# A post-norm decoder on one core: another order of the shared steps around an expert dispatch, a full-height last product in its tiles, and spare products on TensorE

### What does this kernel compute?

```
x = _layernorm(x + _L2_attn_ref(x, ...), axis=-1)                        # layer 6: rotary attention, 16 heads
x = _layernorm(x + _L2_xattn_ref(8, 128, 256, w, u, x, ctx), axis=-1)    # layer 7: weighted key-value recurrence
x = _layernorm(x + _L2_ffn_ref(x, Wg, W1, W2, W3, W1s, W2s, W3s), axis=-1)   # layer 8: experts
```

```
shared = jax.nn.silu(x @ W1s.T) * (x @ W3s.T) @ W2s.T
logits = x @ Wg.T
probs = jax.nn.softmax(logits.astype(jnp.float32), axis=-1)
topk_w, sel = jax.lax.top_k(probs, TOP_K)
h = jax.nn.silu(jnp.einsum('td,efd->etf', x, W1)) * jnp.einsum('td,efd->etf', x, W3)
routed = jnp.einsum('etf,edf->td', h * combine.T[:, :, None], W2)
return (shared + routed)
```

### What was edited?

1. Layer 8's tiles: `pe_down`'s second product takes all 128 rows of `aR` and of the weights instead of 48. `aR` is set to zero once; only its first 48 rows are written later, so the other 80 add nothing.
2. The shared steps are written as loops (`pe_shared`, `act_shared`) in which the gate of step t+2 stands between the turn and the down of step t. Before, the gate of t+1 stood ahead of the turn of t.
3. In the tails of layers 6 and 7, `pe_turn_out(7)` and `dve_add_out(7)` stand before the first shared turn and product; block 7 is turned into bank 0; `pool_divide(7)` stands before a scatter, both last `pool_rstd` stand before the scatters of block 3; and ranks and totals of the last blocks (`pe_visit(7)`, `pe_totals`, `dve_visit(7)`, `dve_slots(6)`, `dve_slots(7)`) stand ahead of the shared steps 2 to 11.
4. Spare products (`pe_spare`: mask products whose result nobody reads) on TensorE: 2 ahead of the mask product in each of steps 24 to 31 of layer 6, and 10, 8, 8, 5 and 3 in the tail.

```diff
+            def pe_shared(self, e, begin, end):
+                for t in range(begin, end):
+                    self.pe_shared_turn(e, t)
+                    if t + 2 < end:
+                        self.pe_shared_gate(e, t + 2)
+                    self.pe_shared_down(e, t)
...
                 e.mm(o, self.aL[i % 2], WL[:, bass.ds(at + 704, 256)], True, False)
-                e.mm(o, self.aR[i % 2][0:48, :], WL[0:48, bass.ds(at + 960, 256)], False, True).then_inc(T.down.sem, 1)
+                e.mm(o, self.aR[i % 2], WL[:, bass.ds(at + 960, 256)], False, True).then_inc(T.down.sem, 1)
...
             def pe(self, e):
                 T = self.T
-                for t in range(SOON8, FRONT8):
-                    if t + 1 < FRONT8:
-                        self.pe_shared_gate(e, t + 1)
-                    if t == SOON8:
-                        self.pe_visit(e, 7)
-                        self.pe_totals(e)
-                    self.pe_shared_turn(e, t)
-                    self.pe_shared_down(e, t)
+                self.pe_shared(e, 2, FRONT8)
...
                 e.wait_ge(*T.acopied.at(TILES8))
                 self.pe_shared_gate(e, FRONT8)
+                self.pe_shared_gate(e, FRONT8 + 1)
                 e.wait_ge(*T.ycopied.at(TILES8))
-                for t in range(FRONT8, 16):
...
+                self.pe_shared(e, FRONT8, 16)
...
                 self.dve_own(e)
+                for a in self.aR:
+                    e.e.memset(a, 0.0)
...
+            def act_shared(self, e, begin, end):
+                for t in range(begin, end):
+                    self.act_shared_copy(e, t)
+                    if t + 2 < end:
+                        self.act_shared_silu(e, t + 2)
+                    if t % 2:
+                        self.act_shared_out(e, t // 2)
...
                         e.wait_ge(*T.exped.at(i - 1))
+                        if i >= 24:
+                            self.pe_spare(e, k, 2)
                         e.mm(k, identb, cbc("mc"), True, False)
...
+            def pe_spare(self, e, bank, n):
+
+                for _ in range(n):
+                    e.mm(bank, identb, cbc("mc"), True, True)
...
                 eight.dve_choose(e, 4)
                 wkv.dve_add_out(e, 6)
+                wkv.dve_add_out(e, 7)
                 eight.dve_shared_prod(e, 0)
-                wkv.dve_add_out(e, 7)
...
-                return banks[1 if b < 4 else 3]
+                return banks[1 if b < 4 else 3 if b < 7 else 0]
```

More of the change, by code:

```diff
@@ L69 @@
 SHARED8 = 2176
-SOON8 = 4
 FRONT8 = 12
@@ L3332, in dve @@
             def dve(self, e):
[L3333 to L3337, removed]
+                self.dve_shared_prod(e, 3)
+                self.dve_table(e)
+                self.dve_shared_prod(e, 4)
+                self.dve_less(e)
+                for t in range(5, FRONT8):
                     self.dve_shared_prod(e, t)
[L3339 to L3342, removed]
                 self.dve_own(e)
+                for a in self.aR:
+                    e.e.memset(a, 0.0)
                 for s in range(TILES8 + 1):
@@ L3405, in act_copy_y @@
                 e.e.copy(self.yg[i % 2], banks[5][:, 256 * (i % 2):256 * (i % 2 + 1)]).then_inc(T.ycopied.sem, 1)
[L3407 to L3414, removed]
+            def act_shared(self, e, begin, end):
[5 more added lines that the diff above has]
+                        self.act_shared_out(e, t // 2)
             def act(self, e):
                 T, l = self.T, self.l
[L3418 to L3421, removed]
+                self.act_shared(e, 2, FRONT8)
                 e.wait_ge(*T.lessmax.at(1))
@@ L3441, in act @@
                 self.act_shared_silu(e, FRONT8)
-                for t in range(FRONT8 + 1, 17):
-                    self.act_behind(e, t)
+                self.act_shared_silu(e, FRONT8 + 1)
+                self.act_shared(e, FRONT8, 16)
                 for b in range(4):
@@ L3652, in pe_tail @@
                 self.pe_out(e, 7)
+                self.pe_spare(e, banks[6], 10)
                 e.wait_ge(*wkv.T.decayarg.at(7))
@@ L3655, in pe_tail @@
                 wkv.pe_turn_out(e, 5)
+                e.wait_ge(*N[l].added.at(8))
+                self.pe_spare(e, banks[1], 8)
                 e.wait_ge(*wkv.T.decayarg.at(8))
@@ L3779, in dve_tail @@
                 wkv.dve_add_out(e, 6)
+                wkv.dve_add_out(e, 7)
                 eight.dve_shared_prod(e, 0)
-                wkv.dve_add_out(e, 7)
+                dve_norm(e, l + 1, 6)
+                eight.dve_shared_prod(e, 1)
+                dve_norm(e, l + 1, 7)
                 eight.dve_visit(e, 5)
-                dve_norm(e, l + 1, 6)
                 eight.dve_choose(e, 5)
-                dve_norm(e, l + 1, 7)
                 eight.dve_slots(e, 4)
-                eight.dve_shared_prod(e, 1)
                 eight.dve_visit(e, 6)
@@ L3792, in dve_tail @@
                 eight.dve_shared_prod(e, 2)
-                eight.dve_shared_prod(e, 3)
+                eight.dve_visit(e, 7)
+                eight.dve_slots(e, 6)
+                eight.dve_slots(e, 7)
             def act(self, e):
@@ L3839, in act_tail @@
                 act_copy_state(e, l + 1, 4)
-                eight.act_behind(e, 0)
+                eight.act_shared_silu(e, 0)
+                eight.act_shared_silu(e, 1)
                 act_copy_state(e, l + 1, 5)
-                eight.act_behind(e, 1)
+                eight.act_shared_copy(e, 0)
                 act_copy_state(e, l + 1, 6)
-                eight.act_behind(e, 2)
                 act_copy_state(e, l + 1, 7)
-                eight.act_behind(e, 3)
-                eight.act_behind(e, 4)
+                eight.act_shared_copy(e, 1)
+                eight.act_shared_silu(e, 2)
+                eight.act_shared_out(e, 0)
+                eight.act_shared_silu(e, 3)
             def pool(self, e):
@@ L3919, in pool_tail @@
                 wkv.pool_sum(e, 7)
+                wkv.pool_divide(e, 7)
                 eight.pool_scatter(e, 2, 2)
-                wkv.pool_divide(e, 7)
                 eight.pool_scatter(e, 2, 3)
                 pool_rstd(e, l + 1, 6)
-                eight.pool_scatter(e, 3, 0)
                 pool_rstd(e, l + 1, 7)
-                for j in range(1, 4):
-                    eight.pool_scatter(e, 3, j)
-                for b in range(4, 8):
+                for b in range(3, 8):
                     for j in range(4):
@@ L4062, in pe_turn_out @@
                     e.wait_ge(*N[self.l - 1].added.at(b + 3))
-                else:
+                elif b < 7:
                     e.wait_ge(*layers[6].T.exped.at(32))
```

26 lines of the change are left out of this document (11 added, 15 removed).

### What did one profiled run look like?

How to read it: one execution, slowest core, us unless ns; L and a number is a source line. 1 busy time by engine, 2 the same in 40 slices (tenths; PEclk the granted TensorE clock), 3 DMA queues, 4 the chain that set the end, 5 groups by cost and what they waited for, 6 DMA issues and landing times. The chain is left out here.

```text
span 1863.2 us, 29627 instructions
## 1 busy us (share of the span) xinstructions
PE 1659.1 (89%) x9876; PEld 1204.8 (65%) x9890; DVE 1169.9 (63%) x3196; ACT 931.2 (50%) x2360; POOL 698.0 (37%) x889
## 2 busy tenths in 40 slices
PE   7998999899999979849999698858999879999996
PEld 6886677678888854427888356635555545555785
DVE  4455677557777765655555547853453668888766
ACT  3212788355555557723433037523342398888342
POOL 1114221223333241442333245562333248878412
PEclk9999999899999999979999899769999989999898
DMA  6003600284570023115432430014333200000021
GB/s 239 29 29 84 123 11 4 95 275 145 199 244 1 1 119 153 36 62 171 127 96 87 162 128 1 16 53 132 97 93 136 113 23 1 1 1 1 1 77 38
DMA packets 48008, 158.59 MB, mean 85 GB/s; under 512 B 7945, under 2 KB 29193, under 8 KB 43474
## 3 DMA queue, kind: packets, MB, share of 16 engines
q1 hardware_dynamic: 35042, 123.87, 19.6%
q0 software_dynamic: 10080, 24.69, 4.1%
q10 hardware_dynamic: 2736, 8.13, 1.5%
HBM read 127.75 MB, written 64.72 MB: 103 GB/s over the span
## 5 line engine op out<-in xcount | busy, mean ns | idle before, releaser
L211 PE MATMUL ps<-R 128*128 128x512 f32 (+4 forms) x1824 | 319.5, 341 | 19.6 <-ACT AR L1612 9.7
L214 ACT ACTIVATE AR<-AR 128x128 f32<-128x128 f32 (+3 forms) x547 | 264.9, 557 | 120.9 <-DVE AR L228 94.0
L211 PEld LDWEIGHTS ps<-R 128*128 128x128 f32 (+1 forms) x1824 | 255.6, 194 | 69.5 <-issue 14.6
L337 PE MATMUL ps<-cf,AR 128*128 128x128 f32 (+1 forms) x1134 | 203.5, 289 | 37.2 <-DVE AR L217 12.7
L337 PEld LDWEIGHTS ps<-cf,AR 128*128 128x128 f32 (+1 forms) x1134 | 135.6, 144 | 154.9 <-issue 71.1
L211 PE MATMUL ps<-AR 64*128 64x128 f32 (+6 forms) x1374 | 205.5, 320 | 9.0 <-DVE AR L217 5.2
L211 PE MATMUL ps<-W,AR 128*128 128x256 f32 (+3 forms) x1184 | 200.6, 349 | 7.9 <-ACT AR L1630 7.9
L211 PEld LDWEIGHTS ps<-AR 128*128 128x128 f32 (+2 forms) x1374 | 154.0, 185 | 36.8 <-issue 24.1
L211 PEld LDWEIGHTS ps<-W,AR 128*128 128x128 f32 (+2 forms) x1184 | 152.4, 163 | 37.9 <-issue 18.4
L231 DVE TENSOR_TENSOR_SCAN AR<-AR,ps 128x512 f32<-128x512 f32 x128 | 153.9, 1215 | 33.5 <-PE ps L337 24.6
L217 POOL TENSOR_TENSOR AR<-AR,CR 128x512 f32<-128x512 f32 x128 | 161.3, 1275 | 35.9 <-DVE AR L231 35.3
(11 more groups left out here) (288 smaller groups left out, 3090.5 us busy)
## 6 DMA issues: line engine op xcount, KB each, us to landing
xs<-in_zero SPq DMA_DIRECT2D x33, 1060.0 KB, 33.5
Y<-xs SPq DMA_DIRECT2D x110, 132.5 KB
W<-in_wts SPq DMA_DIRECT2D x4, 2048.0 KB, 8.3
W<-in_wts SPq DMA_DIRECT2D x5, 1280.0 KB, 7.7
WL<-in_gl SPq DMA_DIRECT2D x3, 2048.0 KB, 12.1
AR<-in_gs SPq DMA_DIRECT2D x1, 6144.0 KB, 31.4
W<-zs SPq DMA_DIRECT2D x12, 512.0 KB, 6.8
WL<-in_ge SPq DMA_DIRECT2D x2, 2528.0 KB, 15.6
```

What stands on the lines that cost most here:

```text
L211: return self.e.matmul(o, l, r, start=start, stop=stop, skip_group_check=True)
L214: return self.e.activation(o, i, f, bias=bias, scale=scale)
L337: return e.e.transpose(o, i, ident[0:n, 0:n])
```

### How long did it take before?

| what | value |
|---|---|
| median of 3 launches | 1869.94 us (1868.65 to 1875.9) |
| the profiled execution | 1865.02 us, its span 1863.2 us |
| PE busy | 1659.1 us, 89% of the span |
| PE weight loads busy | 1204.8 us, 65% |
| DVE / ACT / POOL busy | 1169.9 / 931.2 / 698.0 us |
| mean granted TensorE clock | 0.943 of full speed |

### Faster or slower?

Faster: a run takes 1.4% less time than it did.

| | launches | median | lowest to highest |
|---|---|---|---|
| before | 4 | 1869.3 us | 1866.31 to 1875.9 |
| changed | 4 | 1841.72 us | 1840.51 to 1853.45 |

The ratio is 0.9862, with a 95% interval of 0.9814 to 0.991: faster by 1.4%. The forecast was 1841 us, in a range of 1833 to 1854. The profiled execution of the changed kernel took 1842.11 us, with a span of 1840.3 and a granted clock of 0.946.

What follows compares the result with a forecast made beforehand. TensorE was taken to bound the tiles, and a row of POOL scatters to lead to the first tile. Terms 12.5 + 1.3 + 14.1 + 1.7 - 1.1 = 28.5 us off 1869.9 gave 1841 us, range 1833 to 1854.

Steps and rivals of the forecast that it cites:

- The tiles: Layer 8's tiles from step 8 on: full-height last product saves 0.32 us a tile, ends 0 and 0.34; 12.5 us.
- a rival: Tiles: the narrow product isn't the cause, full-height loads stay exposed and tiles gain nothing; 1855 us, chance 9%.
- The thin covers: Tile steps: VectorE's product with 0.19 us to spare and the row load with 0.50 still come in time.
- The first eight steps: Tile steps 0 to 7: gain between 0 if bandwidth binds and 2.6 if ACT's issue does; 1.3 us taken.
- The sign that step 8's wait would be longer than 2.33: Tile step 8: its wait for weights, 2.33 us before, was to grow in the changed profile.
- The way to the first tile: Tail to first gate: earlier block 7 sum and ranks, scatters bind, first gate at 1269.4 instead of 1283.46; 14.1 us.
- Behind the tiles: Shared steps behind the tiles: two pairs lose their idle for ACT's copies, first silu and product stay exposed; 1.7 us gain.
- Spare products: Steps 24 to 31: spares cost TensorE time where VectorE waits; 1.1 us loss, ends 0.8 gain and 6.9 loss.
- the 0.9 named as a sign of being wrong: Steps 24 to 31: the prediction is wrong if maxima wait longer by more than 0.9 us each.
- The reading of the 2.09 us wait as a stretch at 1.2 GHz: Steps 24 to 31: VectorE's wait, 1.4 us longer than a like one, read as slow clock that denser work may avoid.
- that of the spares: Rival: spares are paid, 6.9 us in the steps and some of 5.6 in the tail; about 1850 us, chance 5%.

Runs made afterwards that it cites:

- e1: The kernel before with only the full-height last product of the tiles and the clearing of aR; ratio to before 0.9963, tile pitch 2.49 us.
- e2: The changed kernel with the last product of the tiles back at 48 rows; ratio to before 0.993, tile pitch 2.83 us.
- e4: The changed kernel with 112 rows in the tiles' last product, 1847.95 us; a sister run with 64 rows took 1860.33 us.
- e7: The changed kernel with ACT's eight late weight loads issued in the shared steps ahead of the tiles instead of in tile steps 0 to 7; median 1836.57 us, ratio to before 0.9818.
- e8: The changed kernel with the gate of shared step t+2 behind the down of step t; fourth visit to first gate 66.7 us instead of 63.4.
- e12: The changed kernel with block 7's turn and sum back behind the first shared turn, product and down; single launch 1838.95 us.
- e5: The changed kernel without any spare product; median 1847.0 us, ratio to before 0.9864.
- e6: The changed kernel without the spare products in steps 24 to 31, with those of the tail; median 1842.8 us, ratio to before 0.9868.
- e9: The changed kernel itself run six times more, with all spare products; median 1847.7 us, ratio to before 0.9874.
- e11: As e10, but without any of the change's spare products in the steps and tail; median 1831.98 us, ratio to before 0.9786.
- e10: e7 with 20 mask products on TensorE between the last shared down and the turn of the first tile's rows; median 1836.37 us, ratio to before 0.9813.

### Why the prediction came out

**The tiles** (12.5 for 39 steps): right in mechanism, a little low in size. The step lost 0.34, the upper of the two ends given, and 39 x 0.34 = 13.3 is what e1 and e2 differ by. The profiled pair shows 13.7, with other stretches of slow clock in both. The Trainium skill's rule (TensorE: Matmul & The Clock Gate, Part 3, The mechanism), that weight loads overlap running products only when their row groups differ, had been the ground of a rival. The traces of before, of the changed kernel and of e1 to e4 disagree with it here: consecutive loads of all 128 rows stayed hidden, and low ones were exposed. Why low ones are exposed no run shows. The thin covers held: among the waits of the changed kernel's tiles from step 8 on a tile's rows stand three times, with 0.9 us in all, and VectorE's product ends no step. Its copy of the turned product ended one in the middle, by 1.64 us, as one did in the kernel before.

**The first eight steps** (1.3): the step that failed. I took the middle between "bound by bandwidth, 0" and "bound by ACT's issue, 2.6". e1 and e2 have 27.1 and 27.2 us at either height, so nothing was gained, and the changed kernel showed 27.5 against 26.5. The sign that step 8's wait would be longer than 2.33 failed too, with 2.11: the saving went into waits for the tiles' rows, 2.9 us, which the prediction had not looked at in these steps. e7 shows what the waits cost: 5.7 us from first gate to step 8's.

**The way to the first tile** (14.1): 14.4 from the fourth visit on. The fourth visit itself came 6.37 us later in the changed profile (1212.06 - 1205.69), so its times are compared with the predicted ones after taking that off. Block 7's sum then starts at 1233.6 (predicted 1234.6), the last ranks come at 1242.9 (1244), the scatters end at 1263.7 (1263.9), SP issues the first load at 1265.6 (about 1266) and the first gate runs at 1269.1 (1269.4). POOL's five blocks of scatters took 27 us (1242.8 to 1270.06), as worked out, and TensorE then waited 5.45. So this chain held step by step.

What it had wrong is the bound of the kernel before, where it let the scatters lead to the first tile. There the load was issued at 1273.59, and TensorE was in its shared steps until 1281:

```profile
1280.34 0.70 PE L211 MATMUL ps<-WL,AR 96*128 96x256 f32 x2 [0.35 <-ACT AR L3381]
...
1281.16 0.44 PE L337 MATMUL ps<-cf,Y 128*128 128x128 f32 x2
```

So the 14.4 have two parts. The load is issued 8.0 us earlier, 59.9 behind the fourth visit instead of 67.9. The first gate follows it 3.5 us later instead of 9.9, another 6.4, because TensorE is through. The second part hangs on the shorter pair of shared steps and on their earlier start. A pair takes 4.00 us (1253.57 to 1257.57), not 4.5. At the 5.50 of before five pairs would last 7.5 us longer, 2 more than the 5.45 of idle: that is an estimate, and e8 measured 3.3 for a pair of 5.70. Of the first part the early turn of block 7 is 2.3 (e12). What the earlier ranks, roots and division bring each no run shows.

**Behind the tiles** (1.7): 1.5, and 1.65 by e8.

**Spare products** (-1.1): the size is not settled. The profiled pair has the steps 2.6 us longer. There VectorE waited 7.1 us ahead of its maxima instead of 3.4, which is 0.5 a step and under the 0.9 named as a sign of being wrong. e5 and e6 aren't told apart from e9, and e11 is 4.4 us faster than e10, so a small loss is what fits best. The reading of the 2.09 us wait as a stretch at 1.2 GHz is borne out: from 1168 to 1172 the granted clock was 0.61. That denser work avoids it is not: with the spares in place the clock was 0.56 and 0.58 from 1172 to 1180, and the wait there 2.31.

**Sum.** 28.5 forecast, 27.6 by the medians of the first four launches of each. That this is within 1 us is partly luck. e9's ratio gives 1.26%, some 23.5 us; all launches together give 22.5, and the profiled pair 22.9, which lacks the 3.7 lost before the changed code. The measured terms are 13.3, 0, 14.4, 1.5 and -2.6, in all 26.6; the forecast was 1.3 too high in the first eight steps and 1.5 in the spares, and 0.8 too low in the tiles. None of the rivals happened; the nearest to it was that of the spares, whose price in the steps showed in the profile.

### What carries over to other kernels?

Look at the weight loads by height: a product over few rows can cost more than one over all 128, and padding it with zeros costs no streaming time, since its columns stay as many. When a wait is for a load, ask which earlier stretch leaves the DMA engines idle and whether the buffer is free by then; here that gave 5.7 us in e7's profile, on top of the change. Before crediting spare products with a faster clock, run the kernel without them a few times, since one profile says either thing.

### What was not expected of the hardware?

- A weight load of 48 or 64 rows waited 0.17 us on issue behind a running product of 256 columns; loads of 96, 112 and 128 rows didn't. The cost isn't in proportion to the rows: 0.34 us a tile at both 48 and 64.
- Where TensorE's granted clock falls differs from launch to launch in unchanged code. It was 1.00 before and 0.91 after from 1100 to 1160 us. The first visit moved from 1159.6 to 1171.1 us among profiles of one program up to there (e12 and e9), and the launch as a whole goes with the mean clock, about 1.5 us for each 0.001.
- DMA engines at a share of 0.95 to 1.00 (277 to 369 GB/s) beside POOL's scatters didn't lengthen the scatters' instructions in e7: 0.97 us each and 0.30 between them, as at a share of 0.32.
